# All experts' second products in fp16 pairs: a four-stage transformer kernel on eight cores

## The chip, the cores and the metric

The kernel runs on the 8 cores of one Trainium2 chip. Every core does the same program on its own 512 tokens, with no traffic between cores. The time is the device time of the slowest core, in microseconds (us). Cores 0 to 3 are one die, cores 4 to 7 the other.

## The reference, cut to what matters

Each core takes x, 512 tokens of 128 numbers, through four stages, each of which normalizes x and adds its result to it:

```python
x = x + L0_attn(layernorm(x))   # attention, 16 heads of 8, window 128, then a gated FFN of 352
x = x + L0_ffn(layernorm(x))    # 8 experts of 256, the best 2 of each token, weights from a router
x = x + L1_attn(layernorm(x))   # attention with a local window of 128 and 2 (of each 256) global keys
x = x + L1_ffn(layernorm(x))    # 8 experts of one layer with bias, the best 2 of each token
```

The stage that the change is about is the second, in which every expert is computed for every token and the two chosen are weighed:

```python
h = silu(einsum('td,edf->etf', flat, w1))      # first product: 128 -> 256
y = einsum('etf,efd->etd', h, w2)              # second product: 256 -> 128
out = einsum('etd,te->td', y, cw)              # cw is zero but for two experts
```

## The kernel before, in words

There is no loop over tiles that sets the order of the work. For each engine a table (`PE_ORDER`, `ACT_ORDER`, `DVE_ORDER`, `POOL_ORDER`) lists steps by name and numbers, and `run` issues them in that order; the two loading queues (SP and ACT) have their orders in the code. Steps of different engines meet through semaphores only. `(L,J)` are layer and tile of 128 tokens, `(H,e)` half of the tokens and expert; `n` of layer 0's attention are three pieces of 1, 1 and 2 tiles.

The steps that matter here, all in the second stage but for the last three:

- `moe_up(H,e)` (TensorE, L779): the first product of expert e for 256 tokens, as fp16 pairs: an fp32 number is cut into a high fp16 part and a low one, and three products (high by high, high by low, low by high) replace the fp32 product. 6 matmuls of 256 columns.
- `moe_silu(H,e)` (ScalarE, L1012) writes the hidden values to one of 4 buffers `hs`, in fp32.
- `moe_down(H,e)`: the second product. For even e it is an fp32 product straight from `hs` (L805; 8 records of 128 columns in the trace). For odd e it is a product of pairs (L798, 12 matmuls of 128 columns), and needs the high part of the hidden values from `hidden_high` (ScalarE, L891), the low part from `hidden_low` (VectorE, L1282), and weights cut into pairs by `split_m2(c)` (GpSimd, L1427 to L1429).
- `moe_scale(H,e)` (VectorE, L1293) adds the product, times the token's weight for e, to `acc`, and frees one of two PSUM banks. The first of a half waits for `gates(H)` on GpSimd (L1453 to L1457), which waits for `pick` on VectorE.
- `rstd`, `rstd_tile` (GpSimd, L1384 and L1385): the reciprocal deviation of a normalization, between VectorE's statistics and its `norm`.
- `silu_table` (ScalarE, L1001) loads the table of silu; `moe_features(H)` is the high part of the stage's input, for which `moe_up(H,0)` waits.
- `warm(n)` (TensorE, L875): `WARM[n]` products of zeros, 512 columns each, whose result nobody reads.
- SP's queue: the first 128 rows of x, then `front_k` (weights of K), then the second 128 rows, then the rest. `half_stats(0,1)` on VectorE waits for the second rows.

## Time and profile before

| | us |
|---|---|
| median of 3 runs | 135.07 |
| the runs | 133.92, 135.07, 135.47 |
| the profiled execution, its own time | 135.73 |
| its slowest core's span (core 1) | 133.9 |
| spans of the others | 132.5 (core 0), 131.4 to 132.0 |
| TensorE busy, core 1 | 124.6 (93%) |
| VectorE busy | 99.0 (74%) |
| ScalarE busy | 84.6 (63%) |
| GpSimd busy | 64.4 (48%) |

The span is from a core's first to its last instruction; the execution's own time is 1.83 us longer. Layer 0's attention and FFN fill about 5 to 50 us, the experts 50 to 84 us, the second attention 84 to 120 us, the last experts the rest.

### The profile page before, as it was taken

The page shows a single profiled execution, that of the slowest core. Times are in us where ns is not written, and L with a number is a line of the kernel's source. Part 1 is how long each engine was busy: PE and PEld are TensorE (multiplying, and loading weights), DVE is VectorE, ACT ScalarE, POOL GpSimd, SP SyncE. Part 2 cuts the span into 40 slices and gives each one's busy share as a digit, 9 for nine tenths or more (in the row PEclk, how much of TensorE's full clock was granted, in tenths as well). Part 3 has the DMA queues.
Part 4 walks back from the last instruction along what each step waited for, and adds up shares of the span by engine and source line. Part 5 has one row for each costly group of instructions (what it writes and reads, how often), then busy time and mean ns, then how long its engine had stood idle before and what let it go on. Part 6 is the DMA issues. An engine that isn't in the chain of part 4 may idle for free.

```text
span 133.9 us, 5449 instructions; the slowest of 8 cores (131.4 to 133.9 us)
## 1 busy us (share of the span) xinstructions
PE 124.6 (93%) x2267; PEld 91.1 (68%) x2267; DVE 99.0 (74%) x297; ACT 84.6 (63%) x194; POOL 64.4 (48%) x128
## 2 busy tenths in 40 slices
PE   7989899899999999999999899699999999999991
PEld 2244565768887877789999777356886888584471
DVE  1168989888664868597797689957897795956793
ACT  3146969967656449653658589937999645480470
POOL 7233540699989572697205994500029712024250
PEclk9999999999999999999999999968999999999999
DMA  4899970000000000000000000000000000000001
GB/s 103 179 187 393 313 258 6 7 2 7 5 5 0 0 5 5 0 0 0 5 0 0 7 0 0 5 0 0 7 5 0 5 5 5 5 0 23 4 0 59
DMA packets 2792, 5.39 MB, mean 40 GB/s; under 512 B 434, under 2 KB 1970, under 8 KB 2508
## 3 DMA queue, kind: packets, MB, share of 16 engines
q1 hardware_dynamic: 2444, 4.73, 12.0%
q10 hardware_dynamic: 324, 0.32, 1.2%
q8 instruction: 18, 0.29, 0.9%
q14 instruction: 6, 0.05, 0.1%
HBM read 4.78 MB, written 0.26 MB: 38 GB/s over the span
## 4 chain that ended last, share of the span: by engine, by line
PE 64%; DVE 12%; ACT 11%; DMA 4%; issue 3%; POOL 3%; SPq 1%; DVEq 0%; POOLq 0%
PE banks L661 7%; PE banks L685 6%; PE banks L779 6%; PE banks L623 6%; PE banks L688 5%; PE banks L805 4%; DMA xin<-x_dram 4%; PE banks L798 4%; ACT k_q_rows L891 3%; PE banks L731 2%; PE banks L666 2%; ACT k_blocks L950 2%; PE banks L634 2%; DVE a L1348 2%; PE banks L855 2%
## 5 line engine op out<-in xcount | busy, mean ns | idle before, releaser
L1162 DVE TENSOR_REDUCE maxima<-banks 128x3 f32<-128x480 f32 (+2 forms) x44 | 25.8, 609 | 4.9 <-PE banks L634 4.7
L980 ACT ACTIVATE probs<-banks 128x512 f32<-128x512 f32 (+1 forms) x36 | 19.9, 583 | 10.9 <-PE banks L666 8.2
L1407 POOL TENSOR_SCALAR k_blocks<-k_q_rows,in_small 96x256 f16<-96x256 f16 (+1 forms) x20 | 9.0, 463 | 24.7 <-ACT k_q_rows L891 24.7
L623 PE MATMUL banks<-k_blocks,k_q_rows 96*32 96x480 f16 (+3 forms) x224 | 17.3, 313 | 2.2 <-DVE maxima L1162 1.4
L1384 POOL TENSOR_SCALAR ve<-mv 128x1 f32<-128x1 f32 (+1 forms) x17 | 4.0, 235 | 31.3 <-DVE mv L1190 15.5
L685 PE MATMUL banks<-probs,v_blocks 128*32 128x64 f32 (+3 forms) x448 | 16.2, 237 | 0.0
L688 PE MATMUL banks<-probs,in_small 128*32 128x128 f32 (+3 forms) x304 | 15.4, 265 | 0.0
L1012 ACT ACTIVATE moe_hidden<-banks 128x512 f32<-128x512 f32 x16 | 9.4, 597 | 6.8 <-PE banks L779 6.5
L891 ACT ACTIVATE k_q_rows<-banks 96x512 f16<-96x512 f32 (+2 forms) x23 | 11.7, 534 | 3.2 <-PE banks L643 1.6
L661 PE MATMUL banks<-k_q_rows,k_blocks 100*128 100x128 f16 (+3 forms) x224 | 13.4, 199 | 0.3
L661 PEld LDWEIGHTS banks<-k_q_rows,k_blocks 100*128 100x128 f16 x224 | 11.0, 97 | 3.4 <-ACT probs L980 1.6
L623 PEld LDWEIGHTS banks<-k_blocks,k_q_rows 96*32 96x32 f16 x224 | 7.0, 96 | 8.1 <-issue 6.2
L779 PE MATMUL banks<-ft_pair,m_pair 128*128 128x256 f16 x96 | 12.5, 272 | 0.0
L685 PEld LDWEIGHTS banks<-probs,v_blocks 128*32 128x32 f32 x448 | 11.0, 109 | 1.6 <-issue 0.4
L1385 POOL TENSOR_TENSOR rs<-ve,minus_half 128x1 f32<-128x1 f32 (+1 forms) x17 | 11.0, 644 | 1.4
L634 PE MATMUL banks<-in_masks 128*32 128x192 bf16 (+1 forms) x144 | 10.6, 245 | 0.0
L779 PEld LDWEIGHTS banks<-ft_pair,m_pair 128*128 128x128 f16 x96 | 9.1, 98 | 1.0 <-DVE ft_pair L1218 0.2
L1293 DVE SCALAR_TENSOR_TENSOR acc<-banks,cw,acc 128x128 f32<-128x128 f32 x28 | 8.5, 344 | 1.7 <-PE banks L805 1.1
L875 PE MATMUL banks<-zeros 128*128 128x512 f16 x23 | 8.4, 498 | 1.0 <-DVE zeros L1060 1.0
L805 PE MATMUL banks<-in_m,moe_hidden 128*128 128x128 f32 x64 | 8.8, 280 | 0.6 <-DVE acc L1293 0.5
L1168 DVE RECIPROCAL denominators<-banks 128x128 f32<-128x128 f32 x8 | 7.6, 954 | 2.0 <-PE banks L688 2.0
L688 PEld LDWEIGHTS banks<-probs,in_small 128*32 128x32 f32 x304 | 9.0, 110 | 0.0
(186 smaller groups left out, 295.6 us busy)
## 6 DMA issues: line engine op xcount, KB each, us to landing
in_m<-w_m SPq DMA_DIRECT2D x2, 1024.0 KB, 11.5
in_dense<-w_dense SPq DMA_DIRECT2D x1, 612.0 KB, 7.2
in_we<-w_we SPq DMA_DIRECT2D x1, 512.0 KB, 14.2
in_second<-w_second SPq DMA_DIRECT2D x1, 328.0 KB, 13.4
in_masks<-w_masks SPq DMA_DIRECT2D x1, 272.0 KB, 6.6
out_dram<-a SPq DMA_DIRECT2D x4, 64.0 KB, 1.6
in_front_q<-w_front_q ACTq DMA_DIRECT2D x1, 192.0 KB, 5.2
in_front_k<-w_front_k SPq DMA_DIRECT2D x1, 130.0 KB, 3.1
```

The costliest lines, as they stand in the source:

```text
L623: pe.matmul(o[:, :, 0:blocks, :], kq[0:PAIR, hg, 1, KB * qb:KB * (qb + 1)], kd[0:PAIR, hg, k0:k0 + blocks, first:first + n, :].rearrange(" ...
L634: mm = pe.matmul(o[:, :, 0:5:4, :], own, mask_q[:, 0:n, :, :], start=False, stop=True, skip_group_check=True)
L661: pe.matmul(b[:, col:col + q], kd[0:ROWS, hg, kb].rearrange("p h k -> p (h k)"), kq[0:ROWS, hg, 1, P * J + q0:P * J + q0 + q], start=(n == ...
L685: pe.matmul(o[KB * hg:KB * (hg + 1), q0:q0 + q], vb[:, kb, hg], p[:, col:col + q], start=(i == 0 and n < HG), stop=False, skip_group_check ...
L688: mm = pe.matmul(o[KB * hg:KB * (hg + 1), P + q0:P + q0 + q], head_sum, p[:, col:col + q], start=False, stop=True, skip_group_check=True)
L779: mm = pe.matmul(pair(2 + u % 2)[:, m], m1p[:, a, at:at + P], fp3[:, b, tok(H)], start=(n == 0), stop=(n == 2))
L805: mm = pe.matmul(bank(u % 2)[:, P * j:P * (j + 1)], hs[:, u % HS, m, P * j:P * (j + 1)], IN["m2"][:, 2 * e + m], start=(m == 0), stop=(m = ...
L891: return act.activation(o, i, ACT.Copy)
L980: act.activation(probs[:, n_fill % 3, 0:n], bank(2 + n_fill % 2)[:, 0:n], ACT.Exp, scale=SCALE).then_inc(s_exp, 1)
L1012: act.activation(hs[:, u % HS], pair(2 + u % 2), ACT.Silu, scale=1.0 / WSCALE).then_inc(s_hs, 1)
L1162: dve.tensor_reduce(mx[:, J, heads[0]:heads[0] + n], bank(n_fill % 2)[:, 0:wide * n].rearrange("p (a b) -> p a b", a=n), AX.X, ALU.max).th ...
L1385: return pool.tensor_tensor(r[:, tiles], ve[:, n, tiles], minus_half[:, 0:tiles.stop - tiles.start], ALU.pow)
```

## The change

1. `moe_down` has one form, the pairs, for all eight experts. `hidden_high` and `hidden_low` are done for each of the 16 (half, expert), `split_m2` cuts four 128 x 128 matrices a time rather than two, and `moe_hidden_pair` has three buffers, one for each unit in flight. `moe_silu` waits for `hidden_low` of four units ago, not for the product. The weights' scale of 1/64 is the same for all experts now, so that the table `halves` goes.
2. The second 128 rows of x are loaded ahead of `front_k`.
3. Zero products: `warm(1)` to `warm(5)` go from 3, 1, 2, 4, 2 to 1, 2, 2, 2, 2; `warm(7)` (4) and `warm(8)` (2) are new, at the second attention's start.
4. All four order tables are new.

```diff
-    max(0,2,0) v(0,1) max_rows(0,1) max(0,2,1) max(0,2,2) exp(0,1,0) exp(0,1,1) max(0,2,3) max(0,2,4) exp(0,1,2)
+    max(0,2,0) v(0,1) max_rows(0,1) max(0,2,1) max(0,2,2) exp(0,1,0) exp(0,1,1) out(0,0) max(0,2,3) max(0,2,4)
...
-        own_head, head_sum, head_mask, gv_mask, number, halves = cols("small", 4, KB, HEADS, D, E, E)
+        own_head, head_sum, head_mask, gv_mask, number = cols("small", 4, KB, HEADS, D, E)
...
-        WARM = (8, 3, 1, 2, 4, 2, 3)
+        WARM = (8, 1, 2, 2, 2, 2, 3, 4, 2)
...
-        hp = sb("moe_hidden_pair", [P, 2, 2, 2, TH], F16)
-        m2p = sb("m2_pair", [P, 2, E // 2, 2, D], F16)
+        hp = sb("moe_hidden_pair", [P, 3, 2, 2, TH], F16)
+        m2p = sb("m2_pair", [P, 2, E, 2, D], F16)
...
             sp.dma_start(xin[:, til(0, 0)], x_v[:, til(0, 0)]).then_inc(s_xin[0], 16)
+            sp.dma_start(xin[:, til(1, 0)], x_v[:, til(1, 0)]).then_inc(s_xin[1], 16)
             load("front_k")
-            sp.dma_start(xin[:, til(1, 0)], x_v[:, til(1, 0)]).then_inc(s_xin[1], 16)
...
-                if e % 2:
-                    pe.wait_ge(s_m2p, e // 2 + 1)
-                    pe.wait_ge(s_hlo, u // 2 + 1)
-                    k = u // 2 % 2
-                    for j in range(2):
-                        at = slice(P * j, P * (j + 1))
-                        for m in range(2):
-                            for n, (a, b) in enumerate(PRODUCTS):
-                                mm = pe.matmul(bank(u % 2)[:, at], hp[:, k, a, m, at], m2p[:, b, e // 2, m],
-                                               start=(m + n == 0), stop=(m == 1 and n == 2))
-                    mm.then_inc(s_y, 1)
-                    return
-                pe.wait_ge(s_hs, u + 1)
+                pe.wait_ge(s_m2p, e // 2 + 1)
+                pe.wait_ge(s_hlo, u + 1)
                 for j in range(2):
+                    at = slice(P * j, P * (j + 1))
                     for m in range(2):
-                        mm = pe.matmul(bank(u % 2)[:, P * j:P * (j + 1)], hs[:, u % HS, m, P * j:P * (j + 1)],
-                                       IN["m2"][:, 2 * e + m], start=(m == 0), stop=(m == 1))
+                        for n, (a, b) in enumerate(PRODUCTS):
+                            mm = pe.matmul(bank(u % 2)[:, at], hp[:, u % 3, a, m, at], m2p[:, b, e, m],
+                                           start=(m + n == 0), stop=(m == 1 and n == 2))
                 mm.then_inc(s_y, 1)
...
+                if n > 6:
+                    pe.wait_ge(s_hs, done("moe_silu", 1, E - 2))
...
-                    act.wait_ge(s_y, u - HS + 1)
+                    act.wait_ge(s_hlo, u - HS + 1)
...
-                if u >= 4:
-                    act.wait_ge(s_y, u - 3)
-                copy(hp[:, u // 2 % 2, 0], hs[:, u % HS]).then_inc(s_hhi, 1)
+                if u >= 3:
+                    act.wait_ge(s_y, u - 2)
+                copy(hp[:, u % 3, 0], hs[:, u % HS]).then_inc(s_hhi, 1)
...
-                dve.wait_ge(s_hhi, u // 2 + 1)
-                k = u // 2 % 2
-                dve.tensor_tensor(hp[:, k, 1], hs[:, u % HS], hp[:, k, 0], ALU.subtract).then_inc(s_hlo, 1)
+                dve.wait_ge(s_hhi, u + 1)
+                dve.tensor_tensor(hp[:, u % 3, 1], hs[:, u % HS], hp[:, u % 3, 0], ALU.subtract).then_inc(s_hlo, 1)
...
-                w = IN["m2"][:, 4 * c + 2:4 * c + 4]
-                high = m2p[:, 0, c]
+                w = IN["m2"][:, 4 * c:4 * (c + 1)]
+                high = m2p[:, 0, 2 * c:2 * (c + 1)].rearrange("p e m d -> p (e m) d")
```

What the new orders do is seen in the engines' rows. The first place is ScalarE where the experts begin: the end of layer 0's `exp`, `moe_features(0)` (the first ft_pair), the silu table (ACT_TABLE_LOAD and warmed), then the first silus. Before:

```order
L980 ACTIVATE probs<-banks 128x512 x5
L891 ACTIVATE ft_pair<-banks 128x256
L1001 ACT_TABLE_LOAD
L1001 ACTIVATE warmed<-minus_half 128x1
L987 ACTIVATE ft<-banks,in_front_k 128x128
L1012 ACTIVATE moe_hidden<-banks 128x512 x2
```

and now:

```order
L975 ACTIVATE probs<-banks 128x512 x5
L996 ACT_TABLE_LOAD
L996 ACTIVATE warmed<-minus_half 128x1
L886 ACTIVATE ft_pair<-banks 128x256
L982 ACTIVATE ft<-banks,in_front_k 128x128
L1007 ACTIVATE moe_hidden<-banks 128x512
```

The table is loaded ahead of the features that `moe_up(0,0)` waits for, no longer behind them.

The second place is VectorE around the first gate weights: `pick` (picked), `hidden_low` (moe_hidden_pair), the FFN's gating for the second half (rope_t, gt) and the first `moe_scale` (acc from x1). Before:

```order
L1262 SCALAR_TENSOR_TENSOR picked<-in_small,top_places 128x8 x2
L1282 TENSOR_TENSOR moe_hidden_pair<-moe_hidden,moe_hidden_pair 128x512
L1084 TENSOR_SCALAR nrm1<-h0,mv,rs 128x128
L1262 SCALAR_TENSOR_TENSOR picked<-in_small,top_places 128x8 x2
L1293 SCALAR_TENSOR_TENSOR acc<-banks,cw0,x1 128x128 x2
```

and now:

```order
L1273 TENSOR_TENSOR moe_hidden_pair<-moe_hidden,moe_hidden_pair 128x512
L1079 TENSOR_SCALAR nrm1<-h0,mv,rs 128x128
L1234 MAX top_logits<-banks 128x8 x2
L1250 TENSOR_TENSOR top_gap<-top_logits 128x2
L1241 MAX_INDEX top_places<-top_logits,banks 128x8 x2
L1254 TENSOR_SCALAR picked<-in_small,top_places 128x8 x4
L1273 TENSOR_TENSOR moe_hidden_pair<-moe_hidden,moe_hidden_pair 128x512 x3
L1195 SCALAR_TENSOR_TENSOR rope_t<-tanh_t,banks 128x256 x2
L1284 SCALAR_TENSOR_TENSOR acc<-banks,cw0,x1 128x128 x2
```

Three `hidden_low` in a row stand now between the marks that `gates(0)` needs and the first `moe_scale`, with two steps of the FFN behind them.

The third place is TensorE at the second attention's start, around the block-masked score fills (k_blocks by k_q_rows, with in_masks) of the first tile. Before, `turn_half(3,1)` (in_ident by nrm0) followed the fourth fill directly:

```order
L623 MATMUL banks<-k_blocks,k_q_rows 32x512
L631 MATMUL banks<-in_masks 32x512
L631 MATMUL banks<-in_masks 32x4x96
L631 MATMUL banks<-in_masks 32x4x64
L631 MATMUL banks<-in_masks 32x4x32
L523 MATMUL banks<-in_ident,nrm0 128x128 x2
```

and now:

```order
L625 MATMUL banks<-k_blocks,k_q_rows 32x512
L633 MATMUL banks<-in_masks 32x512
L633 MATMUL banks<-in_masks 32x4x96
L633 MATMUL banks<-in_masks 32x4x64
L633 MATMUL banks<-in_masks 32x4x32
L870 MATMUL banks<-zeros 128x512 x2
L525 MATMUL banks<-in_ident,nrm0 128x128 x2
```

Four more products of zeros stand between the second fill and the third, where there were none.

## Rows read from the trace of the kernel before

**Rows 1.** The page: the granted clock of TensorE in 40 slices, in tenths.
```profile
PEclk9999999999999999999999999968999999999999
```

**Rows 2.** Cores: span and mean granted clock.
```profile
core 1: 133.9 us, clock 0.987
core 2: 132.0 us, clock 1.000
```

**Rows 3.** The expert stage: stretch, its length, busy time of each engine, clock, DMA.
```profile
49.00:84.40 35.40, 34.31 (x436) 29.44 (x430) 27.64 (x95) 24.42 (x50) 20.54 (x37) 1.00 0.01 2
```

**Rows 4.** Chain of waits, expert stage: start, length, what; the two forms of `moe_down`.
```profile
66.94 0.95 PE banks L805 x8
...
69.35 0.67 PE banks L798 x12
```

**Rows 5.** Groups of instructions: count, busy us, mean ns, idle before.
```profile
L1282 DVE TENSOR_TENSOR moe_hidden_pair<-moe_hidden,moe_hidden_pair 128x512 f16<-128x512 f32 x8 | 5.6, 704 | 0.1
...
L891 ACT ACTIVATE moe_hidden_pair<-moe_hidden 128x512 f16<-128x512 f32 x8 | 5.0, 630 | 0.2
L1416 POOL TENSOR_TENSOR m_pair<-in_m,m_pair 128x512 f16<-128x512 f32 x4 | 4.6, 1159 | 0.3
...
L1429 POOL TENSOR_TENSOR m_pair<-in_m,m_pair 128x256 f16<-128x256 f32 x4 | 2.7, 670 | 0.3
...
L1414 POOL TENSOR_SCALAR m_pair<-in_m 128x512 f16<-128x512 f32 x4 | 2.5, 622 | 0.0
```

**Rows 6.** Timeline, core 1, ScalarE where the experts begin.
```profile
50.15 0.38 ACT L891 ACTIVATE ft_pair<-banks 128x256 f16<-128x256 f32 x1 [0.62 <-PE banks L523]
...
50.55 1.28 ACT L1001 ACT_TABLE_LOAD   x1
...
52.30 1.07 ACT L1012 ACTIVATE moe_hidden<-banks 128x512 f32<-128x512 f32 x2
```

**Rows 7.** Timeline, core 1: GpSimd alone, then beside a `hidden_low` of VectorE.
```profile
47.60 0.19 POOL L1384 TENSOR_SCALAR ve<-mv 128x2 f32<-128x2 f32 x1 [2.01 <-DVE mv L1079]
...
60.80 0.39 POOL L1427 TENSOR_SCALAR m_pair<-in_m 128x256 f16<-128x256 f32 x1
...
61.16 0.95 POOL L1428 TENSOR_SCALAR in_m<-in_m 128x256 f32<-128x256 f32 x1
61.17 0.68 DVE L1282 TENSOR_TENSOR moe_hidden_pair<-moe_hidden,moe_hidden_pair 128x512 f16<-128x512 f32 x1
```

**Rows 8.** Timeline, core 1: the second rows of x, and zero products.
```profile
6.90 0.29 DVE L1071 BATCH_NORM_STATS2 st<-xin 128x6 f32<-128x128 f32 x1 [2.17 <-DMA xin<-x_dram]
...
19.93 0.82 PE L875 MATMUL banks<-zeros 128*128 128x512 f16 x3
```

**Rows 9.** Timeline, core 0: the second rows of x.
```profile
5.80 0.29 DVE L1071 BATCH_NORM_STATS2 st<-xin 128x6 f32<-128x128 f32 x1 [0.93 <-DMA xin<-x_dram]
```

**Rows 10.** One line on cores 0, 1: durations, first and last start, forms.
```profile
L1162 DVE TENSOR_REDUCE maxima<-banks x44: 308/650/693, 12.6 to 109.2; 128x3 f32<-128x480 f32 x30, 128x4 f32<-128x512 f32 x8, 128x1 f32<-128x160 f32 x6
L1162 DVE TENSOR_REDUCE maxima<-banks x44: 308/650/693, 13.7 to 110.6; 128x3 f32<-128x480 f32 x30, 128x4 f32<-128x512 f32 x8, 128x1 f32<-128x160 f32 x6
```

**Rows 11.** Busy time of engines at the second attention's start, core 1.
```profile
85.00:86.00 1.00, 0.13 (x6) 0.15 (x8) 1.00 (x4) 0.99 (x3) 0.83 (x3) 1.00 0.00 0
...
89.00:90.00 1.00, 1.00 (x3) 0.34 (x1) 0.00 (x0) 0.00 (x0) 0.00 (x0) 0.50 0.00 0
```

**Rows 12.** The same on core 2.
```profile
85.00:86.00 1.00, 0.46 (x8) 0.15 (x8) 1.00 (x3) 0.98 (x4) 0.82 (x2) 1.00 0.00 0
```

**Rows 13.** Two lines on core 1, first and last start.
```profile
L1293 DVE SCALAR_TENSOR_TENSOR acc<-banks,cw,acc x28: 334/342/351, 57.8 to 84.0; 128x128 f32<-128x128 f32 x28
L828 PE MATMUL banks<-gpt,gv x2: 589/641/693, 101.4 to 101.9; 64*128 64x512 f32 x2
```

**Rows 14.** The same lines on core 2.
```profile
L1293 DVE SCALAR_TENSOR_TENSOR acc<-banks,cw,acc x28: 338/343/352, 57.4 to 83.6; 128x128 f32<-128x128 f32 x28
L828 PE MATMUL banks<-gpt,gv x2: 589/641/693, 99.5 to 100.0; 64*128 64x512 f32 x2
```

More of the change, by code:

```diff
@@ L114 @@
-    expert(3,3) collect
+    ffn_up(0,1) ffn_up(0,2) exp(0,3,0) exp(0,3,1) pv(0,2,4) pv(0,3,0) ffn_down(0) exp(0,3,2) out(0,2) exp(0,3,3)
+    pv(0,3,1) exp(0,3,4) pv(0,3,2) pv(0,3,3) pv(0,3,4) turn_half(2,0) turn_tile(1,2) moe_up(0,0) out(0,3) moe_up(0,1)
+    moe_up(0,2) route_logits(0) moe_up(0,3) turn_tile(1,3) moe_down(0,0) ffn_up(1,0) ffn_up(1,1) ffn_up(1,2)
+    moe_up(0,4) moe_down(0,1) moe_down(0,2) ffn_down(1) moe_up(0,5) moe_down(0,3) moe_up(0,6) moe_up(0,7)
+    moe_down(0,4) turn_half(2,1) moe_down(0,5) moe_up(1,0) moe_up(1,1) moe_down(0,6) moe_down(0,7) route_logits(1)
@@ L115 @@
+    expert(0,1) out(1,2) logits(1) exp(1,3,3) exp(1,3,4) pv(1,3,1) pv(1,3,2) pv(1,3,3) pv(1,3,4) turn_tile(4,2)
+    expert(1,0) out(1,3) logits(2) expert(1,1) expert(2,0) turn_tile(4,3) expert(2,1) logits(3) expert(3,0)
+    expert(3,1) expert(3,2) expert(3,3) collect
 """
@@ L134 @@
[L134 to L137 removed]
+    blocks_act(0,1,2) max_high(0,0) max_rows(0,0) high_k(2) high_q(2) exp(0,0,0) rows_act(0,1,3) exp(0,0,1) exp(0,0,2)
```

143 lines of the change are left out of this document (67 added, 76 removed).

## The prediction, before the run

> **What bounds the kernel now.** I read the page first: in the row of the granted clock two of the 40 slices, at 87 to 94 us, are below full speed [rows 1]. The list of cores comes next: core 1, the slowest, has a mean clock of 0.987 and a span of 133.9 us; core 2 has 1.000 and is 1.9 us shorter [rows 2]. So the time of an execution is made by a core that is late for two reasons of its own, and by what all cores share.
>
> *The clock.* On core 1 TensorE was busy 0.13 of the microsecond from 85; at 89 to 90 it was always busy and got 0.50 of its clock, 1.2 GHz in place of 2.4 [rows 11]. Core 2 was busy 0.46 in the same microsecond [rows 12] and kept the full clock. From the last sum of the experts to the global keys' product core 1 took 101.4 - 84.0 = 17.4 us, core 2 99.5 - 83.6 = 15.9 [rows 13, 14]: a fall costs 1.5 us.
>
> *The front.* The second 128 rows of x come to VectorE at 6.90 on core 1, at 5.80 on core 0 [rows 8, 9]. The first maximum is 13.7 against 12.6, the last 110.6 against 109.2 [rows 10]: what is late at the front is late by as much at the end.
>
> *The experts.* From 49 to 84.4 TensorE is busy 34.31 of 35.40 us, VectorE 27.64, ScalarE 24.42, GpSimd 20.54 [rows 3]. TensorE is the bound and VectorE the next, with 7.76 us idle.
>
> **The change, part by part.**
>
> *Second products.* On the chain an fp32 product of one unit (half, expert) takes 0.95 us, a product of pairs 0.67 [rows 4]. Eight units change form: 8 x 0.28 = 2.2 us off TensorE, all in the stage where it is the bound.
>
> *High and low parts.* Eight more `hidden_low` at 0.704 are 5.6 us for VectorE, eight more `hidden_high` at 0.630 are 5.0 us for ScalarE [rows 5]. ScalarE goes from 24.4 to 29.4 of 35.4: hidden, and if that cover failed a unit would be 0.63 later. VectorE goes to 33.3 of 35.4. It alone lets the stage shrink by 2.1 us, and only if it never waits; its waits now are partly for others (gate weights, deviations, TensorE), which no order removes.
>
> *Weights' pairs.* A chunk of `split_m2` goes from 256 to 512 columns: the subtraction from 0.670 to 1.159, each of two scalings from 0.39 to 0.62 [rows 5, 7], so +0.95, four times 3.8 us for GpSimd. Two chunks (1.9 us) lie ahead of `rstd(2,0)`, before which GpSimd was idle 2.01 us [rows 7]: hidden, by 0.1. The others have their idle time too; taken at nothing, 0.5 if not.
>
> *The silu table.* It loads in 1.28 us and stood behind the features that `moe_up(0,0)` waits for; now it stands ahead of them [rows 6]. The last `exp` ended at 49.5, so the features come at about 51.4 instead of 50.5, and TensorE, which has finished `pv` by then, waits some 0.7 us; the first silu comes at 52.45 instead of 52.30. 0.7 of the 2.2 is given back.
>
> So the stage: TensorE alone would give 2.2 - 0.7 = 1.5, VectorE alone at most 2.1. Bounds: 2.1 gained, 3 lost (the slower rival). I take 0.5 gained, nearer to nothing than to the bound, since VectorE would be busy 33.3 of 34.9, 95%, in strict order, where it had 78% [rows 3].
>
> The skill bears on this place. First the row: GpSimd's scaling of 256 columns took 0.39 alone and 0.95 where it began together with a `hidden_low` [rows 7], so each of these can hold GpSimd for 0.56 us. The Trainium skill, GPSIMD Engine Reference, section 8, Key points, says that GpSimd shares its SBUF interfaces with VectorE and that they contend when a VectorE instruction has two SBUF inputs; by that rule all eight new ones, which read two, cost it. The trace agrees at this place. What it does to the time is a rival below.
>
> *Second rows of x.* Their load moves one place ahead in SP's queue, `front_k` one behind. SP issues a load each 0.4 to 0.5 us, and the rows no longer travel behind 130 KB. Bounds: nothing (the weights of Q, from ScalarE's queue, are late instead), and 1.1, the whole difference of cores 0 and 1 [rows 8, 9]. `warm(1)` and `warm(4)`, which lie on the path of the first tiles, lose 4 products together, at 0.27 each [rows 8]. I take 0.9 for a core such as core 1 and 0.3 for the others, since their TensorE and VectorE wait for K's and Q's products there and not for the rows. `front_k` later costs nothing: the features need it only behind the transposes.
>
> *Zero products.* `warm(7)`, 4 x 0.27 = 1.1 us, stands where TensorE was idle 0.87 [rows 8, 11]; `warm(8)`, 0.55, stands ahead of the transposes of the second half, which waited there only for their norm. What is too long delays that half's features. Bounds: 0, if TensorE had to wait for the norm as long, and 0.2 + 0.55; I take +0.3, between the two. Against that the idle microsecond from which core 1 fell to 1.2 GHz is filled: -1.5 on cores where it fell.
>
> *Orders.* Elsewhere the same steps are exchanged with neighbours; in the attentions TensorE and VectorE change the lead, and at the end VectorE's picks and the tile's statistics. No row prices this: I take 0, with 0.7 to either side, about half of what one late start was worth (1.1).
>
> *Sum.* The profiled execution took 135.73, 1.83 above its span, and 0.66 above the median of 135.07; the fastest run had 133.92, which is a span of 132.1, as if no clock had fallen. Core 1: 133.9 - 0.9 - 0.5 - 1.5 + 0.3 = 131.3. A core like core 2: 132.0 - 0.3 - 0.5 + 0.3 = 131.5. This is the slowest: 131.5 + 1.83 = **133.3**. Its own range is 132.4 to 134.1.
>
> **The rivals.** A measurement of this kernel can tell about 1% from no change: faster is below 133.7, slower above 136.4.
>
> *The clock falls anyway* on one core of eight, there or where TensorE now waits for VectorE. For: core 2 was also idle half of that microsecond and did not fall, so that what decides is not the idle time alone [rows 11, 12]. Against: 1.6 us of products are in that gap. 133.3 + 1.5 = 134.8: no change.
>
> *GpSimd's chain becomes the path.* Three `hidden_low` in a row stand beside the four small operations of `gates(0)`, with two steps of the FFN behind them before the first `moe_scale`. If GpSimd is held through all three, 3 x 0.56 = 1.7 us, less some 0.5 of cover: +1.2, and 134.5. For: [rows 7]. Against: the marks may be done early enough. By the rule of the skill on shared interfaces this is what happens.
>
> *All is gained.* The stage shrinks by the 2.1 that VectorE allows: 133.3 - 1.6 = 131.7.
>
> *Slower: VectorE starves TensorE.* Its place is `hidden_low`, for which every `moe_down` now waits. VectorE's 7.76 us idle must take 5.6. If only a third of them, 2.6, lies where parts are ready, the stage grows by 3.0, and TensorE, idle a tenth of it, falls to 1.2 GHz once, 1.5. 133.3 + 0.5 + 3.0 + 1.5 = 138.3. It decides from 2.6 us of both together. For: in-order VectorE at 95%. Against: high and low parts have three buffers now, two units deep ahead of the product.
>
> *It doesn't do what it says*: faster products, but orders that lose as much elsewhere, about 135.
>
> **Chances.** Forecast 0.44, the clock 0.20, GpSimd's chain 0.14, all gained 0.08, slower 0.10, nothing 0.04. Of the forecast's 0.44, 0.36 lie below 133.7; with all gained and 0.02 of GpSimd's chain that is 0.46 faster. Slower: 0.10, and 0.01 of the clock. The rest, 0.43, is within 1%. The range, 131.8 to 135.8, leaves out most of the slower case and half of all gained.
>
> **What would show it.** In the profile after, units on the chain at 0.67, none at 0.95. The stage, from the first `moe_up` to the last `moe_scale`, 0.5 shorter, VectorE above 90% busy in it, and TensorE with waits on `hidden_low` or `acc`, not full. `moe_up(0,0)` near 51.5 less the front's gain. The second rows at VectorE before 6 us on every core. No core with a clock below 1.00 from 85 to 92. The prediction is wrong if the stage shrinks by more than 1.5 or grows, if the granted clock falls within it, or if the front moves by less than 0.2 on cores like core 2.

## The result

The changed kernel took 137.92 us (median of 4 runs, 137.54 to 138.17), the kernel before beside it 135.27 (133.92 to 136.09). The ratio is 1.020, with a 95% interval of 1.015 to 1.026: **slower**, by 2.65 us; the interval leaves open whether by a little less or a little more than 2%. In some executions the cores of one die run at a lower clock for a long stretch and the time is longer; medians here are over all runs, ratios leave such runs out. The forecast was 133.3 us, its range ended at 135.8; direction and size both missed.

### The profile after

The list of cores, span and mean granted clock of each:

```profile
core 0: 134.4 us, clock 1.000
core 1: 136.2 us, clock 1.000
...
core 4: 136.1 us, clock 0.987
core 5: 134.0 us, clock 1.000
```

Core 1 is again the slowest; this time not one slice of its clock is shown low, where [rows 1] has two (the section on the front shows why that is not the whole truth). The page, core 1: busy time of each engine, the clock in tenths, the chain of waits by engine:

```profile
PE 123.6 (91%) x2302; PEld 89.1 (65%) x2302; DVE 101.4 (74%) x305; ACT 89.0 (65%) x202; POOL 70.4 (52%) x128
...
PEclk9999999999999999999999999999999999999999
...
PE 50%; POOL 13%; ACT 12%; DVE 11%; issue 8%; DMA 3%; ACTq 0%; DVEq 0%; POOLq 0%
```

GpSimd is on 13% of the chain, where it was on 3%; TensorE is on half of it, where it was on 64%:

```profile
PE 64%; DVE 12%; ACT 11%; DMA 4%; issue 3%; POOL 3%; SPq 1%; DVEq 0%; POOLq 0%
```

Groups of instructions on core 1: the second products in their two forms before, then all of one form, and the low parts:

```profile
L805 PE MATMUL banks<-in_m,moe_hidden 128*128 128x128 f32 x64 | 8.8, 280 | 0.6 <-DVE acc L1293 0.5
L798 PE MATMUL banks<-m_pair,moe_hidden_pair 128*128 128x128 f16 x96 | 6.7, 219 | 0.0
```

```profile
L798 PE MATMUL banks<-m_pair,moe_hidden_pair 128*128 128x128 f16 x192 | 13.0, 219 | 1.8 <-DVE acc L1284 1.0
...
L1273 DVE TENSOR_TENSOR moe_hidden_pair<-moe_hidden,moe_hidden_pair 128x512 f16<-128x512 f32 x16 | 10.8, 683 | 0.3 <-ACT moe_hidden_pair L886 0.2
```

So the products themselves went from 15.5 to 13.0 us of TensorE's time: they did get cheaper.

All cores do the same work, so I compare one whose clock stayed whole in both profiles: core 5, 131.4 us before and 134.0 after. These 2.6 us are as much as the difference of the medians. Windows of core 5 over the expert stage (stretch, length, busy time of TensorE, its weight loads, VectorE, ScalarE, GpSimd, clock, DMA), before in the first fence, after in the second:

```profile
49.00:84.40 35.40, 34.02 (x414) 29.03 (x413) 27.91 (x98) 24.75 (x48) 20.39 (x36) 1.00 0.01 2
```

```profile
49.00:86.00 37.00, 33.14 (x432) 26.76 (x432) 31.70 (x105) 28.00 (x56) 19.20 (x32) 1.00 0.01 2
```

TensorE was idle 1.4 us and is idle 3.9; VectorE was busy 79% and is busy 86% of a longer stretch. What TensorE waits for there, after, core 5 (us in total, times, longest):

```profile
PEld banks L798 <- DVE acc L1284: 2.2, 3, 1.1
...
PE banks L525 <- DVE nrm L1079: 1.3, 2, 0.6
...
PE banks L798 <- DVE acc L1284: 1.0, 2, 0.7
...
PE banks L798 <- DVE moe_hidden_pair L1273: 0.8, 2, 0.5
```

The first is of the weight loads. The last three are of the products themselves: 1.3 us for a `norm` that is to be transposed, 1.0 for a sum that frees a bank, 0.8 for a `hidden_low`. All are waits for VectorE. The windows above end at a time, not at the stage's end; from the first maximum to the end of the last sum, core 5, before, after and (for later) e10:

```profile
12.81:83.47 70.66, 67.63 (x1289) 54.89 (x1277) 55.98 (x160) 49.25 (x106) 43.99 (x83) 1.00 0.10 32
12.59:84.71 72.12, 66.55 (x1325) 52.32 (x1311) 59.32 (x168) 53.30 (x114) 44.63 (x79) 1.00 0.11 37
12.93:82.33 69.40, 66.00 (x1325) 52.49 (x1310) 54.89 (x160) 53.01 (x114) 42.33 (x79) 1.00 0.10 32
```

TensorE's busy time falls by 1.1 us and its idle time rises by 2.5, from 3.0 to 5.6: the stretch is 1.5 longer.

**Where the 2.6 us are.** The starts of a few instructions divide the program: the first maximum, the last residual of layer 0 (residual(0,3)), the first and the last sum of the experts (`acc`, moe_scale), the last maximum, the last residual of layer 1, the end. Distances in us, each from an undisturbed core; R is residual(0,3), and the third column is part of the fourth:

| kernel (core) | first max. to R | R to first sum | R to last sum | to last max. | to last residual | to the end |
|---|---|---|---|---|---|---|
| before (5) | 39.3 | 4.1 | 31.0 | 25.0 | 12.3 | 11.0 |
| changed (5) | 38.4 | 6.4 | 33.4 | 24.8 | 13.4 | 11.5 |

With the first maximum itself, 12.8 before and 12.6 after, the change in finer figures is -0.2 -0.95 +2.4 -0.2 +1.05 +0.45 = 2.55. The distances from R to the sums, and from the last maximum on, repeat to 0.1 us on nearly all cores of a kernel where the clock stayed whole, so they resolve far more than the total. The other two don't so well. The first maximum to R is up to 0.7 us longer on some cores (up to 1.0 in e1), and the last sum to the last maximum varies by 0.3 between the cores after, by 0.6 in e12 and e13, and is 1.2 to 1.4 longer on three cores of e1 and one of e9 without any low clock in their profile; what does that is open. The table goes on with the experiments at the end of the next section.

Within the stage the sums of each half stand closer together. First and last start of the sums, core 5, before and then after (the second row of each are the first sums of the four tiles):

```profile
L1293 DVE SCALAR_TENSOR_TENSOR acc<-banks,cw,acc x28: 337/342/352, 56.9 to 83.1; 128x128 f32<-128x128 f32 x28
L1293 DVE SCALAR_TENSOR_TENSOR acc<-banks,cw,x x4: 342/347/351, 56.2 to 74.3; 128x128 f32<-128x128 f32 x4
```

```profile
L1284 DVE SCALAR_TENSOR_TENSOR acc<-banks,cw,acc x28: 319/340/351, 59.2 to 84.4; 128x128 f32<-128x128 f32 x28
L1284 DVE SCALAR_TENSOR_TENSOR acc<-banks,cw,x x4: 335/341/351, 57.3 to 76.1; 128x128 f32<-128x128 f32 x4
```

From the timeline, the first half's sums went from 13.3 to 12.4 us, first start to last, and the second half's from 9.1 to 8.5. How much of that is the cheaper products is not shown: a half that starts late finds products ready, and that alone shortens it. And each half starts later, the first 1.1 us and the second 1.8 (starts on core 5's own clock; 1.35 and 2.0 if counted from its first maximum). Both starts are the first moe_scale of a half, which waits for GpSimd's gates. Timeline of core 5 after, the two gates, with VectorE beside the second (start, length, what, idle before and for whom):

```profile
54.73 2.02 DVE L1273 TENSOR_TENSOR moe_hidden_pair<-moe_hidden,moe_hidden_pair 128x512 f16<-128x512 f32 x3
54.90 0.59 POOL L1445 TENSOR_TENSOR picked<-picked 128x16 f32<-128x16 f32 x1 [1.77 <-DVE picked L1254]
55.45 0.75 POOL L1446 TENSOR_TENSOR picked<-picked 128x16 f32<-128x16 f32 x1
56.28 0.54 POOL L1448 TENSOR_TENSOR picked<-picked,top_lean 128x16 f32<-128x16 f32 x1
56.90 0.22 POOL L1449 TENSOR_TENSOR cw<-picked 128x16 f32<-128x16 f32 x1
...
71.77 0.70 POOL L1376 TENSOR_TENSOR rs<-ve,minus_half 128x2 f32<-128x2 f32 x1
73.63 1.28 DVE L1273 TENSOR_TENSOR moe_hidden_pair<-moe_hidden,moe_hidden_pair 128x512 f16<-128x512 f32 x2
73.80 1.19 POOL L1445 TENSOR_TENSOR picked<-picked 128x16 f32<-128x16 f32 x1 [1.33 <-DVE picked L1254]
75.86 0.61 DVE L1284 SCALAR_TENSOR_TENSOR acc<-banks,cw,x 128x128 f32<-128x128 f32 x2 [0.95 <-POOL cw L1449]
```

An operation that takes 0.22 us alone takes 0.54 to 1.19 beside a hidden_low, and ends when VectorE's run of them ends (73.63 + 1.28 = 74.91; 73.80 + 1.19 = 74.99). The second gates also start 1.33 us after GpSimd is free, since the picks now stand behind norm(3,0) in VectorE's order.

### The profile page after: what moved, and what is told of

Its sections match the earlier page's. It is cut to its first block, busy times and chain, and to the rows that moved or that the text cites. A ratio compares the mean times of both kernels' runs of the same rounds, so it can differ in the third digit from the quotient of the medians.

```text
span 136.2 us, 5543 instructions; the slowest of 8 cores (134.0 to 136.2 us)
## 1 busy us (share of the span) xinstructions
PE 123.6 (91%) x2302; PEld 89.1 (65%) x2302; DVE 101.4 (74%) x305; ACT 89.0 (65%) x202; POOL 70.4 (52%) x128
## 3 DMA queue, kind: packets, MB, share of 16 engines
q1 hardware_dynamic: 2444, 4.72, 12.3%
## 4 chain that ended last, share of the span: by engine, by line
PE 50%; POOL 13%; ACT 12%; DVE 11%; issue 8%; DMA 3%; ACTq 0%; DVEq 0%; POOLq 0%
PE banks L663 6%; PE banks L687 5%; PE banks L690 5%; DVE acc L1284 4%; PE banks L625 4%; PE banks L848 4%; DMA in_rope<-w_rope 3%; ACT k_q_rows L886 3%; POOL rs L1376 3%; ACT probs L975 2%; ACT k_blocks L945 2%; PE banks L870 2%; PE banks L668 2%; PE banks L844 2%; ACT v_blocks L886 2%
## 5 line engine op out<-in xcount | busy, mean ns | idle before, releaser
L1398 POOL TENSOR_SCALAR k_blocks<-k_q_rows,in_small 96x256 f16<-96x256 f16 (+1 forms) x20 | 9.7, 500 | 26.2 <-ACT k_q_rows L886 26.2
L1375 POOL TENSOR_SCALAR ve<-mv 128x1 f32<-128x1 f32 (+1 forms) x17 | 4.2, 247 | 21.1 <-DVE mv L1074 11.5
L798 PE MATMUL banks<-m_pair,moe_hidden_pair 128*128 128x128 f16 x192 | 13.0, 219 | 1.8 <-DVE acc L1284 1.0
L798 PEld LDWEIGHTS banks<-m_pair,moe_hidden_pair 128*128 128x128 f16 x192 | 11.2, 98 | 3.8 <-DVE acc L1284 2.2
L781 PE MATMUL banks<-ft_pair,m_pair 128*128 128x256 f16 x96 | 12.5, 272 | 0.7 <-ACT ft_pair L886 0.5
L886 ACT ACTIVATE moe_hidden_pair<-moe_hidden 128x512 f16<-128x512 f32 x16 | 10.0, 630 | 1.7 <-PE banks L798 1.1
L1273 DVE TENSOR_TENSOR moe_hidden_pair<-moe_hidden,moe_hidden_pair 128x512 f16<-128x512 f32 x16 | 10.8, 683 | 0.3 <-ACT moe_hidden_pair L886 0.2
L870 PE MATMUL banks<-zeros 128*128 128x512 f16 x26 | 9.5, 485 | 1.0 <-DVE zeros L1055 1.0
L636 PE MATMUL banks<-in_masks 128*32 128x192 bf16 (+1 forms) x144 | 10.1, 238 | 0.0
```

Source lines behind the costliest of these rows:

```text
L781: mm = pe.matmul(pair(2 + u % 2)[:, m], m1p[:, a, at:at + P], fp3[:, b, tok(H)], start=(n == 0), stop=(n == 2))
L798: mm = pe.matmul(bank(u % 2)[:, at], hp[:, u % 3, a, m, at], m2p[:, b, e, m], start=(m + n == 0), stop=(m == 1 and n == 2))
L870: pe.matmul(bank(1 if n < 6 else 2).rearrange("p (a n) -> p a n", a=4), zeros[:], zeros[:].unsqueeze(1).broadcast_to([P, 4, P]), start=Tru ...
L886: return act.activation(o, i, ACT.Copy)
L1273: dve.tensor_tensor(hp[:, u % 3, 1], hs[:, u % HS], hp[:, u % 3, 0], ALU.subtract).then_inc(s_hlo, 1)
```

## The experiments

All expectations were on record before the runs. Ratios are to the kernel before on the same chip, with 95% intervals.

### Which part carries the loss: e1, e2

Edits: the expert stage (fp16 pairs and the orders of the four engines between turn_tile(1,2) and moe_down(1,7)) put into the kernel before (e1), taken out of the changed one (e2).

> The kernel before, with the expert stage alone changed: all second products from fp16 pairs and the new orders of the four engines between the last turn of layer 0's third tile and the last expert sum; loads, zero products, layer 0's order and everything behind the stage as before. Theory S (the stage itself is the loss: on the undisturbed core 5 the stretch from residual(0,3) to the last expert sum went from 31.0 to 33.4 us): that stretch is 33.2 to 33.6 here too, and the time is 2.0 to 2.6 us over the kernel before, some 137.5 us. Rival O (the stage only looks longer because it starts in another order, and the loss lies in the orders around it and in the front): the stretch is 30.5 to 31.5 us and the time within 0.7 us of the kernel before.

> The changed kernel with the expert stage alone put back: every second expert by pairs and the old orders of the four engines in that stretch; loads, zero products (the two behind the stage too), layer 0's and the later orders as changed. Theory S: the stretch from residual(0,3) to the last expert sum is 31 us again and the time falls by 2.0 to 2.6 us to some 135.5 us; what is left over the kernel before is front and later orders. Rival O: at most 0.7 us comes back, 137.2 us or more.

e1: 140.94 us, 1.035 (1.027 to 1.043). e2: 136.92 us, 1.008 (1.004 to 1.012). From R to the last sum e2 has 31.0, as theory S says, e1 35.0, which is 1.6 more than the changed kernel itself. Its time, 5.6 us over the kernel before, is well past the 2.0 to 2.6 that theory S expected: beside the 4.0 of this stretch, R comes up to 1.0 late on four of its cores and the clock or the open 1.3 us of above adds to others. e2's time is some 1 us under the changed kernel's, where 2.0 to 2.6 was expected; in its profile four of eight cores ran the front at half clock (below). So the stage is the larger part of the loss, and it depends on what stands behind it; the 0.9 us gained ahead of R need the stage and layer 0's new order together (39.2 and 39.3 with either alone). e2's table row also shows the later orders by themselves (with the two groups of zero products): 0.7 us less to the last maximum, 1.1 more to the last residual, 0.4 more to the end.

### The front: e3, e4, e16

```diff
 sp.dma_start(xin[:, til(0, 0)], ...)
+sp.dma_start(xin[:, til(1, 0)], ...)      # e3, e16; taken back in e4
 load("front_k")
-sp.dma_start(xin[:, til(1, 0)], ...)
-WARM = (8, 3, 1, 2, 4, 2, ...)            # e16; taken back in e4
+WARM = (8, 1, 2, 2, 2, 2, ...)
```

> The kernel before with one edit: the second tile's rows of x are asked for ahead of the first keys' weights (front_k). Theory F (the weights now come late: in the changed kernel the first features projection's successor waited for them on six cores, from 5.4-6.6 to 6.3-7.5 us): the first maximum comes 0.5 to 1.0 us later on most cores, and the time is 0.3 to 1.0 us over the kernel before. Rival (the forecast's: the second rows hold the front on cores with late loads): first maximum 0.3 us earlier on most cores and 0.9 on core 1, time 0.3 to 0.9 us under the kernel before. Nothing: within 0.3 us, the two offset each other.

> The changed kernel with its front put back: load order and the number of zero products in places 1 to 5 as before, all else as changed. Theory F (front): the cores that ran the front's projections at 0.63 us each (half clock) until 10 us have the full clock sooner, the first maximum on the slowest cores comes 1.0 to 1.5 us earlier, and the time is 0.7 to 1.5 us under the changed kernel, some 136.8 us. Rival (no part of the loss lies in the front: the cores wait for each other or for the stage): within 0.3 us of the changed kernel's 137.9 us.

> The kernel before with the whole edit of the front: second tile's rows ahead of front_k and the changed numbers of zero products in places 1 to 5. Theory F (the place of the load costs, as in e3, 0.8%; the fewer zero products give part of it back on cores whose inputs came in time): first maximum 0.2 us sooner on the fastest cores, 14 to 14.7 us on the slowest; time 0.2 to 1.0 us over the kernel before. Rival (forecast): 0.3 to 0.9 us under it.

e3: 136.43 us, 1.008 (1.002 to 1.013). e4: 138.20 us, 1.015 (1.006 to 1.025), nothing to be told from the changed kernel. e16: 135.79 us, 1.0003 (0.996 to 1.005). The whole front edit makes no difference to the time that ten runs show; the load alone costs a little. The rows do come sooner (VectorE's statistics of them at 4.54 on core 1 after, 6.90 in [rows 8]), but what follows now waits for front_k. Timeline after, core 4, where that wait is longest:

```profile
8.06 0.48 PEld L541 LDWEIGHTS banks<-features,in_front_k 128*128 128x128 f32 x2 [1.95 <-DMA in_front_k<-w_front_k]
...
8.64 0.63 PE L542 MATMUL banks<-features,in_front_k 128*128 128x128 f32 x2
```

and core 5, where it is 1.21 us:

```profile
7.04 0.30 PEld L541 LDWEIGHTS banks<-features,in_front_k 128*128 128x128 f32 x2 [1.21 <-DMA in_front_k<-w_front_k]
...
7.36 0.39 PE L542 MATMUL banks<-features,in_front_k 128*128 128x128 f32 x2
```

Core 4's granted clock is 0.56 in the microsecond from 8 and 0.50 in the next, its projections take 0.63 instead of 0.39, and its first maximum comes at 14.7, core 5's at 12.6. But the same happens where there was no wait and no fall is shown. Core 1, after: a projection, and the window from 8 to 9 us, whose clock reads 1.00:

```profile
8.69 0.63 PE L542 MATMUL banks<-features,in_front_k 128*128 128x128 f32 x2
...
8.00:9.00 1.00, 1.00 (x6) 0.91 (x5) 0.00 (x0) 0.00 (x0) 0.07 (x1) 1.00 0.98 133
```

Its projections take the 0.63 us that core 4's take at 0.50, so here, before some 10 us, the clock column can't be trusted and the projections' duration can. By that measure half clock at the front is much more frequent with the new front: 38 of 88 cores in eleven profiles, against 4 of 48 in six profiles with the old one, and 2 of 8 with the load alone (e3). With the new front the first maximum comes at 12.4 us on average on cores whose projections took 0.39, where the old front has 12.8; on the 38 others it comes at 13.9. Over all cores both fronts have 13.0. So the edit gives the cores at full clock some 0.5 us, and takes 1.5 from two cores in five. Whether it is the late load or the fewer zero products that takes the clock is not separated, since e3 has one profile only. Theory F's mechanism is there, its 0.7 to 1.5 us for the total are not: e4, with the old front, still had one core at half clock, and that one was its slowest.

### The gates: e5, e6, e7

```diff
 hidden_low(0,1) and on, VectorE's order                                # e5, e7
-hidden_low(0,1) hidden_low(0,2) hidden_low(0,3) ffn_silu(1,0) ffn_silu(1,1) moe_scale(0,0)
+ffn_silu(1,0) ffn_silu(1,1) moe_scale(0,0) hidden_low(0,1) hidden_low(0,2) hidden_low(0,3)
-hidden_low(1,2) hidden_low(1,3) moe_scale(1,0)
+moe_scale(1,0) hidden_low(1,2) hidden_low(1,3)
 half_aggr(3,0), VectorE's order                                        # e6, e7
-peak(0,1) hidden_low(1,1) shift(0,1) norm(3,0) pick(0,1,0) pick(0,1,1) pick(0,1,2)
+peak(0,1) pick(0,1,0) shift(0,1) pick(0,1,1) pick(0,1,2) hidden_low(1,1) norm(3,0)
```

> The changed kernel with five steps of VectorE's order moved: hidden_low(0,1), (0,2), (0,3) behind moe_scale(0,0), and hidden_low(1,2), (1,3) behind moe_scale(1,0), so that no hidden_low runs while GpSimd makes the gates. Theory C (GpSimd's four small operations of gates are held up by VectorE's hidden_low beside them: 0.59, 0.75, 0.54 and once 1.19 us against 0.22): they take 0.22 each in both halves, the first expert sum of layer half 0 starts 1.0 us sooner after the first maximum (43.7 instead of 44.7), the second half's first sum comes another 0.9 sooner, and the stage ends 1.0 to 1.9 us sooner. Rival D (VectorE's own work sets the stage, and its order only shifts it): gates is 0.22 each, but the lows now come late for TensorE's products, and the last sum moves by less than 0.5 us.

> The changed kernel with one move in VectorE's order in the second half of the experts: peak(0,1), shift(0,1) and the three pick(0,1) stand ahead of hidden_low(1,1) and norm(3,0) instead of behind them; nothing else. Theory C+O (gates(1) starts late, 1.33 us after GpSimd is free, since the picks stand behind norm(3,0), and then falls beside two hidden_low): gates(1) starts right behind rs, 1.3 us sooner, and the sum of expert (1,0), 75.9 on core 5, comes 1.2 to 2.0 us sooner; the last sum 1.0 to 1.8 sooner. Rival (TensorE or VectorE is full there and the sum waits for something else): the last sum moves by less than 0.5 us.

> The changed kernel with both moves of VectorE's order (lows behind the gates in both halves, picks of the second half sooner). Theory C+O: first half 1.0 us sooner, second half 1.5 to 2.0 sooner, last sum 2.0 to 3.0 us sooner than the changed kernel's, 69 us behind the first maximum, where the kernel before has 70.3 (and the changed kernel 71.8); time 135.0 to 136.0 us. Rival D: less than 1 us in all.

e5: 141.15 us, 1.044 (1.033 to 1.055). e6: 136.86 us, 1.013 (1.001 to 1.026). e7: 139.29 us, 1.031 (1.021 to 1.042). GpSimd in e5, core 2:

```profile
54.23 0.22 POOL L1445 TENSOR_TENSOR picked<-picked 128x16 f32<-128x16 f32 x1 [1.77 <-DVE picked L1254]
54.40 0.22 POOL L1446 TENSOR_TENSOR picked<-picked 128x16 f32<-128x16 f32 x1
55.48 0.22 POOL L1448 TENSOR_TENSOR picked<-picked,top_lean 128x16 f32<-128x16 f32 x1 [0.85 <-ACT top_lean L1018]
```

The hold by hidden_low is shown: moved away, each operation is back at 0.22. But the first sum comes no sooner (6.3 us behind R): the third operation now waits 0.85 us for ScalarE's gate_exp, which stands behind two conversions, and two steps of the FFN are still ahead of moe_scale on VectorE. And the lows come late for TensorE: R to the last sum 35.8. On two cores of e5 and four of e7 the granted clock fell to 0.5 for 3.4 us between 62 and 68 us, and the same distance is 1.5 longer there (37.3 and 36.3). Theory C was right on the mechanism and wrong on its worth; rival D's lateness came, and larger. e6 gives the sum of expert (1,0) 0.9 us nearer to the first maximum and the last one 0.8 (32.6 instead of 33.4), under the 1.0 to 1.8 expected, since GpSimd's third operation there still took 1.34 us beside a low. e7 has both edits and 34.8, not the 31 of theory C+O.

### The engines' load: e10, e11

Both are changed kernels that leave out part of the small remainders: in e10 the even experts' hidden rows, in e11 the even experts' weights, give their high half in place of the low one (so that its main term is counted twice in the sum). TensorE's products keep number and form; in e10 they wait for the high part instead of the low one, and moe_silu no longer waits for an even expert's low.

```diff
-for n, (a, b) in enumerate(PRODUCTS): ... hp[:, u % 3, a, m, at] ...
+for n, (a, b) in enumerate(PRODUCTS): ... hp[:, u % 3, a * (e % 2), m, at] ...   # e10, and no hidden_low(H, even)
-    ... m2p[:, b, e, m]
+    ... m2p[:, b * (e % 2), e, m]                    # e11, scaling and subtraction over 256 columns, not 512
```

> The changed kernel without VectorE's hidden_low of the even experts (eight of 0.68 us, 5.5 us in all): their second products take the high half of the hidden rows in its place, so the small remainder of these rows is left out of the sums. Everything else, the number of TensorE's products too, stays. Theory V (VectorE's added load holds the stage): from residual(0,3) to the last sum 30.5 us or less instead of 33.4, both gates start sooner. Rival P (GpSimd's splits hold it): 33 us. Rival O (the order of the steps and ScalarE's conversions hold it): 32 to 33 us, by no more than the lifted gates.

> The changed kernel with GpSimd's splits of the second weights cut to what they were for the lower half: scaling and subtraction over the odd experts' 256 columns only, the even experts' products take the high half of their weights twice, so their small remainder is left out. Some 0.7 us less GpSimd work in each of four chunks. Theory P (GpSimd's longer splits hold the stage): last sum 1 to 2 us sooner, the stage 31.5 to 32.5 us. Theory V or O (they lie beside other work but for the rs of the last tile, which waited 0.3 us): 33.1 to 33.4 us.

e10 took 134.66 us, e11 136.72, one run each. R to the last sum: 30.7 and 32.8 us, from 33.4. From the first maximum to the end of the last sum TensorE is idle 3.4 us in e10, where the changed kernel has 5.6 and the kernel before 3.0 (the three windows in the section on the result). VectorE's eight added lows cost the stage 2.7 us: 30.7 is just over theory V's bound of 30.5 and far from P's and O's. GpSimd's longer splits cost 0.6, between what P and V said. So the eight lows are the main cause, and the splits a lesser one. e10 takes away three things together, VectorE's time for the lows, the products' and moe_silu's waits for them and their hold on GpSimd, and no run separates the first two; the hold is the least, since the first sum comes only 0.4 sooner.

### The mend: e12, and why it failed

```diff
 ScalarE's order
-features_tile(0,3) moe_silu(0,3) hidden_high(0,2) hidden_high(0,3) gate_exp(0,0)
+gate_exp(0,0) features_tile(0,3) moe_silu(0,3) hidden_high(0,2) hidden_high(0,3)
 VectorE's order (and e6's move)
-hidden_low(0,1) hidden_low(0,2) hidden_low(0,3) ffn_silu(1,0) ffn_silu(1,1) moe_scale(0,0) ffn_gate(1,0)
+hidden_low(0,1) moe_scale(0,0) hidden_low(0,2) ffn_silu(1,0) ffn_silu(1,1) ffn_gate(1,0) hidden_low(0,3)
```

> A version that keeps all pairs and mends what was found: the kernel before's loads, zero products in the front and later orders; warm(7) and warm(8) kept; the picks of the second half sooner as in e6; ScalarE's gate_exp(0,0) two places sooner, ahead of features_tile(0,3), and hidden_low(0,2) and (0,3) behind moe_scale(0,0), so that GpSimd's gates of the first half run free. Theory (the first half's gates wait both for VectorE's lows and for ScalarE's gate_exp): GpSimd's small operations 0.22 us but for the first, the first expert sum 1.0 us sooner (43.7 us behind the first maximum), the last sum 70.0 to 70.6 behind it, where the kernel before has 70.3; from there 48.5; time within 0.7 us of the kernel before. Rival V (VectorE is full in the first half, and what the gates gain it loses on the lows): first sum sooner, but last sum still 71.0 us or more; time 0.5 to 1.5 us over the kernel before.

138.12 us, 1.022 (1.016 to 1.028). The first sum comes 5.4 us behind R instead of 6.3, as expected; the gates do free it. The last sum does not follow: 34.5 us, and less the 1.6 that the old later orders add (below) 32.9, against e6's 32.6 with the late gates. (e12 has this addition too: one of its lows takes 2.42.) What the gates gain, the lows that are pushed behind them lose. This is rival V.

### What the old later orders add: e9, e15, e13

Edits: e9 puts back the orders behind the stage on all four engines; e15 on GpSimd alone; e13 on all but GpSimd, with e6's move and the old front.

```diff
 GpSimd's order behind gates(1)                                         # e9, e15
-blocks_pool(1,0,3) x2(0) rstd(3,1) blocks_pool(1,1,3) bias_pair x2(1)
+x2(0) bias_pair blocks_pool(1,0,3) x2(1) rstd(3,1) blocks_pool(1,1,3)
```

> The changed kernel with the orders of all four engines behind the expert stage put back (last attention and last experts), the zero products warm(7) and warm(8) kept. Theory T (the later orders are 1 us of the loss: residual(1,3) came 0.4 us later behind the last expert sum with the old stage and 0.8 with the new, and the end 0.5 us later behind that, because VectorE frees the banks for TensorE's last expert products late): from the last expert sum to the end of the span 48.5 us on undisturbed cores instead of 49.6, last maximum to last residual 12.3 instead of 13.4, last residual to end 11.0 instead of 11.5; time 1.0 to 1.2 us under the changed kernel. Rival (the later stretch is longer because of the state in which the expert stage leaves the engines, GpSimd above all): 49.3 us or more remain.

> The changed kernel with GpSimd's order behind gates(1) alone put back: x2(0) and bias_pair ahead of blocks_pool(1,0,3). Theory B: a hidden_low at about 80 us takes about 2.5 us beside bias_pair's subtraction, and residual(0,3) to the last sum takes 35.0 us instead of 33.4. Rival (old orders of other engines): 33.4 to 33.6 us.

> All pairs, with the best of what was found: the kernel before's loads, front zero products and later orders of TensorE, ScalarE and VectorE, but GpSimd's later order as changed (bias_pair behind both blocks_pool), picks of the second half sooner, warm(7) and (8) kept. Theory B (in e1, e9 and e12 the stage took 1.6 us more because GpSimd's bias_pair, early, ran its 2.1 us subtraction beside a hidden_low, which then took 2.48 us instead of 0.68): residual(0,3) to the last sum 32.6 us as in e6, from there to the end 48.7 us as in e9; time 135.8 to 137.0 us. Rival (the 1.6 us come from the old orders of the other engines): the stage takes 34.2 us.

e9: 138.99 us, 1.032 (1.024 to 1.040). e15: two runs, 139.2 us, and 143.5 with the clock of cores 4 to 7 at 0.90 to 0.92. e13: 136.35 us, 1.007 (1.003 to 1.011; one of its eleven runs took 622.9 us, and nothing on record says why). e9's later stretches are those expected (48.7 us from the last sum to the end, 49.6 in the changed kernel), but its stage takes 35.0, like e1's. So does e15's, where only GpSimd's order differs from the changed kernel's; and e13's, with GpSimd's order as changed, takes the 32.6 of e6. GpSimd's order alone decides. Timeline of e15, core 2:

```profile
78.03 2.12 POOL L1439 TENSOR_TENSOR be_pair<-in_be,be_high 2x1024 f16<-2x1024 f32 x1
78.23 2.48 DVE L1274 TENSOR_TENSOR moe_hidden_pair<-moe_hidden,moe_hidden_pair 128x512 f16<-128x512 f32 x1
80.86 0.83 PE L799 MATMUL banks<-m_pair,moe_hidden_pair 128*128 128x128 f16 x12 [1.39 <-DVE moe_hidden_pair L1274]
```

The hold goes the other way here. GpSimd's subtraction of bias_pair begins 0.20 us ahead of a hidden_low, which then takes 2.48 us instead of 0.68, and TensorE waits 1.39 for it. The changed kernel's order moved bias_pair behind this place. The Trainium skill, SBUF — State Buffer, Who interferes with whom, says that a VectorE instruction with two SBUF inputs contends with a GpSimd instruction that reads SBUF, that this contention is an exclusive lock, and that the order of issue decides which of the two blocks. The traces agree both ways: 1.19 us for a GpSimd operation of 0.22, 2.48 for a VectorE one of 0.68.

e13 is the best version with all pairs, 0.7% over the kernel before; no version that computes the whole result beat the kernel before.

### Zero products and the end: e8, e14

```diff
-max(1,0,0) max(1,0,1) max(1,0,2) max(1,0,3) turn_half(3,1)            # e8, in the kernel before, TensorE
+max(1,0,0) max(1,0,1) warm(7) max(1,0,2) max(1,0,3) warm(8) turn_half(3,1)
-gated(1,1) peak(1,3) ... shift(1,3) ... gated(1,2) ... gated(1,3)     # e14, in the changed kernel, VectorE
+gated(1,1) gated(1,2) peak(1,3) ... shift(1,3) gated(1,3) ...
```

> The kernel before with one edit: the zero products warm(7) (4) and warm(8) (2) between the first scores of the last attention. Theory W (they keep TensorE at 2.4 GHz behind the stage; the kernel before fell there on some cores and then took 26.3 to 26.6 instead of 25.0 us from the last expert sum to the last maximum): no core shows such a fall; undisturbed cores pay 0.1 to 0.5 us for them; the time is 0 to 1.0 us under the kernel before. Rival (they cost what they take on all cores, and the falls go on): 0.2 to 0.8 us over the kernel before, cores with 26.5 us remain.

> The changed kernel with two steps of VectorE's last stretch moved: gated(1,2) directly behind gated(1,1), and gated(1,3) behind shift(1,3). Theory T (TensorE's last expert products wait 0.40 us for the bank that gated(1,2) and gated(1,3) empty): last residual to the end of the span 11.0 to 11.2 us instead of 11.5. Rival (the 0.5 us come from the order of the picks or of ScalarE): 11.4 to 11.5 us.

e8: 135.37 us, 1.000 (0.994 to 1.005); last sum to last maximum 25.15 us instead of 25.0. Among the 14 profiles with the two groups of zero products no core of 112 fell to half clock between 84 and 97 us; among the 4 without them 5 of 32 did. They do their work and cost 0.2, but falls elsewhere remain (two cores of e8 had a granted clock of 0.82 to 0.83 from 61 to 67 us), and the time does not tell. e14: last residual to the end 11.0 us instead of 11.5, as before, in one run of 137.58 us (read on cores 0 to 3; the others had low clocks): theory T holds for these 0.4.

| kernel (core) | first max. to R | R to first sum | R to last sum | to last max. | to last residual | to the end |
|---|---|---|---|---|---|---|
| e1 (0) | 39.2 | 6.4 | 35.0 | 25.4 | 12.3 | 11.0 |
| e2 (0) | 39.3 | 4.1 | 31.0 | 24.3 | 13.4 | 11.4 |
| e5 (2) | 38.4 | 6.3 | 35.8 | 24.9 | 13.4 | 11.4 |
| e6 (3) | 38.4 | 6.4 | 32.6 | 24.8 | 13.4 | 11.4 |
| e8 (5) | 39.3 | 4.1 | 31.0 | 25.1 | 12.3 | 11.0 |
| e9 (1) | 38.4 | 6.4 | 35.0 | 25.4 | 12.3 | 11.0 |
| e10 (5) | 38.4 | 6.0 | 30.7 | 25.1 | 13.4 | 11.5 |
| e11 (5) | 38.4 | 6.4 | 32.8 | 24.8 | 13.4 | 11.4 |
| e12 (2) | 38.4 | 5.4 | 34.5 | 26.0 | 12.3 | 11.0 |
| e13 (5) | 38.4 | 6.4 | 32.6 | 25.3 | 12.5 | 11.0 |
| e14 (0) | 38.4 | 6.4 | 33.4 | 24.8 | 13.4 | 11.0 |
| e15 (2) | 38.4 | 6.4 | 35.0 | 25.0 | 13.4 | 11.4 |

## Why the prediction was wrong

- **The stage: the term that failed.** I took 0.5 us off, from TensorE's 1.5 and VectorE's bound of 2.1. Measured from R it is +2.4; with the 0.9 gained ahead of R, +1.5. The slower rival (VectorE starves TensorE, stage +3.0) had the mechanism and nearly the size: without the eight added lows the stage takes 30.7 us (e10). I gave it 0.10 where it should have led. The error was to read "VectorE would be 95% busy" as a small gain left over: I subtracted busy times and put no wait of TensorE for VectorE into the sum. In a strict order whatever VectorE serves then comes later, and the trace has the waits on all of it: on norms 1.3 us, on the sums that free banks 1.0, on lows 0.8. The rival's reason, that every product waits for its low, is only the last of these; its size is partly luck. The fall to half clock that it added (1.5) did not come with it in this profile, but did, at just that price, in e5 and e7.
- **Products.** The price of a unit was right [rows 4]: the group of products lost 2.5 us of busy time. From the first maximum to the end of the last sum TensorE's busy time fell by only 1.1; where the rest went is not shown. Its idle time rose by 2.5.
- **GpSimd's chain.** It had a rival of +1.2 in the first half. The hold was there (0.59, 0.75, 0.54 for 0.22 each, 1.2 us together), but it was not alone: e5 took it away and ScalarE's gate_exp waited in its place; e12 took both away, and VectorE's lows took the time. What I had not priced at all is the second half, where the picks moved behind norm(3,0): 0.8 of the 2.4 (e6). The 3.8 us of longer splits, "taken at nothing, 0.5 if not", cost 0.6 (e11).
- **The silu table.** Predicted to give back 0.7. Not so: on core 5 the first silu started at 50.74 after and 51.43 before. The table began at 47.81, when the last exp was over; in the kernel before that was at 48.7 on this core. The prediction took its 49.5 from core 1, which is later from the front on, and left out that the orders ahead would end the exps 0.9 sooner.
- **The second rows of x.** They came sooner, as said. The 0.3 us for most cores came on those at full clock (some 0.5), but not as the gain of a kernel: what was left out is that two cores in five lose 1.5 to half clock with the new front, and the slowest core makes the time. "front_k later costs nothing" failed as well: it is what the projections then waited for, 1.21 us on core 5 and 1.95 on core 4. Load and fewer zero products together are worth nothing (e16). The prediction priced the four products taken away at 0.27 each and not what they did for the clock.
- **The zero products.** Right: no fall behind the stage, 0.2 paid where 0.3 was taken. But "-1.5 on cores where it fell" is no gain in the time of the kernel (e8: 1.000); most likely because of eight cores another is slow for another reason, such as the front.
- **The orders, "I take 0, with 0.7 to either side".** Measured 1.3 over the whole rest, -0.2, +1.05 and +0.45 (0.4 of the last is one place in VectorE's order, e14). With the stage of before the later orders and the two zero groups cost 0.8 together (e2), so they are outside my bounds with the new one. What the rest of the +1.1 is remains open: on undisturbed cores the distance from last sum to last residual was 37.3 us before, 37.7 in e2 and e9, 38.1 after and 37.8 to 38.3 by core in e12; no run split this further. Nor is it shown why the 0.9 ahead of R needs both layer 0's new order and the new stage.

## What to carry to other kernels

An edit that moves work from the bound engine to the next one should be priced by the waits it makes per unit, not by the room left in a sum of busy times: at 86% busy VectorE already cost TensorE more than the cheaper products gave. A share of the chain is no price either: here GpSimd's went from 3% to 13%, yet cutting its longer splits gave 0.6 us and cutting VectorE's lows 2.7. Ask of each chain that crosses engines (here the gates: VectorE's picks, ScalarE's exp, GpSimd's four operations) what is queued ahead of each link; mending one link only hands the wait to the next. Cut the program by events that all cores share and compare distances: the better ones repeat to 0.1 us where the total scatters by 1%, and show gains and losses that cancel in it. Look at all cores before trusting such a distance, since some of them vary by more.
